# Head products of a fused attention and expert kernel: values stationary in 32-column strips, with a copy and a transpose behind them

**Trace summary.** One profiled execution on the slowest core, in us unless ns is written; L12 is line 12 of the kernel. 1 busy time (PEld: TensorE's weight loads), 2 busy tenths in 40 slices (PEclk: granted clock), 3 DMA queues, 4 the chain that ended last, 5 costly groups with the idle time before them and its releaser, 6 DMA issues.

```text
span 435.0 us, 7952 instructions
## 1 busy us (share of the span) xinstructions
PE 365.3 (84%) x2340; PEld 305.5 (70%) x2341; DVE 268.2 (62%) x790; ACT 155.5 (36%) x293; POOL 154.8 (36%) x146
## 2 busy tenths in 40 slices
PE   3768998897988697948989791999989998999990
PEld 3546978777877686838666370688978797888880
DVE  2746384875778767445666779566656666654261
ACT  1312243343443334313336431545434444433130
POOL 3212111513223151501404685437334242432584
PEclk9655696988999999697999997799999999999997
DMA  4999477454758577395101010412323232310692
GB/s 140 119 275 115 110 106 157 101 113 127 152 142 168 134 140 168 93 215 135 49 29 49 26 49 0 132 52 84 106 82 103 81 98 74 107 46 12 184 289 95
DMA packets 40732, 48.46 MB, mean 111 GB/s; under 512 B 5792, under 2 KB 35876, under 8 KB 40707
## 3 DMA queue, kind: packets, MB, share of 16 engines
q1 hardware_dynamic: 36178, 38.93, 39.7%
q0 software_dynamic: 3456, 8.56, 6.3%
q10 hardware_dynamic: 1072, 0.66, 0.6%
HBM read 21.55 MB, written 12.62 MB: 79 GB/s over the span
## 4 chain that ended last, share of the span: by engine, by line
PE 52%; DMA 19%; DVE 14%; issue 5%; POOL 4%; ACT 3%; POOLq 1%; SPq 1%; DVEq 0%; ACTq 0%
PE ps L1420 19%; DMA stacks<-mx_t 12%; PE ps L1240 8%; PE ps L1226 4%; DMA ctx_s<-in_ctx_t 3%; DMA stacks<-expert_rows 3%; PE ps L1333 3%; DVE jump L1052 3%; PE ps L1204 2%; PE ps L1215 2%; PE ps L1170 2%; PE ps L1471 2%; DVE mx L863 2%; PE ps L1386 2%; POOL x_all L585 2%
## 5 line engine op out<-in xcount | busy, mean ns | idle before, releaser
L1240 PE MATMUL ps<-v_s,probs 128*128 128x96 f32 x512 | 70.0, 292 | 0.0
L863 DVE TENSOR_REDUCE mx<-ps 128x8 f32<-128x1024 f32 x32 | 39.2, 1224 | 44.9 <-PE ps L1215 43.7
L1240 PEld LDWEIGHTS ps<-v_s,probs 128*128 128x128 f32 x512 | 65.8, 207 | 0.8
L558 POOL DMA_INDIRECT expert_rows<-v_s,slot_u x39 | 38.4, 983 | 68.0 <-ACT v_s L762 52.8
L626 ACT ACTIVATE probs<-ps 128x1024 f32<-128x1024 f32 x32 | 32.7, 1023 | 43.6 <-PE ps L1226 43.6
L1226 PE MATMUL ps<-stacks 99*128 99x128 bf16 x256 | 23.1, 243 | 20.7 <-DMA stacks<-mx_t 20.5
L532 POOL DMA_INDIRECT dispatched<-row_s,slot_u x32 | 31.7, 991 | 21.2 <-issue 15.1
L1100 DVE TENSOR_TENSOR probs<-ps,probs 128x256 f32<-128x256 f32 x39 | 16.6, 425 | 31.1 <-ACT probs L755 31.0
L1226 PEld LDWEIGHTS ps<-stacks 99*128 99x128 bf16 x256 | 18.6, 110 | 24.1 <-DMA stacks<-mx_t 18.3
L1420 PE MATMUL ps<-fc_hi,xs_hi 128*128 x78 | 34.3, 440 | 0.0
L1420 PE MATMUL ps<-fc_lo,xs_hi 128*128 x78 | 30.9, 396 | 0.0
(11 more groups left out here) (201 smaller groups left out, 850.0 us busy)
## 6 DMA issues: line engine op xcount, KB each, us to landing
stacks<-work SPq DMA_DIRECT2D x96, 128.0 KB, 4.1
probs<-dispatched SPq DMA_DIRECT2D x39, 129.0 KB, 2.1
fc_s<-in_fc SPq DMA_DIRECT2D x8, 512.0 KB, 4.6
stacks<-expert_rows SPq DMA_DIRECT2D x8, 512.0 KB, 5.7
fc_s<-in_fc SPq DMA_DIRECT2D x8, 256.0 KB, 4.7
xt_all<-xt_grp SPq DMA_DIRECT2D x8, 256.0 KB, 3.9
ctx_s<-in_ctx_t SPq DMA_DIRECT2D x8, 192.0 KB, 4.8
x_all<-in_x SPq DMA_DIRECT2D x1, 1536.0 KB, 10.1
```

The costliest lines, as they stand in the source:

```text
L558: nc.gpsimd.indirect_dma_start(ys, bass.IndirectOffsetOnAxis(dst_u[:, r:r + 1], 0), y_out[:, r, :], None, bounds_check=2 * T - 1, oob_is_e ...
L863: nc.vector.reduce_max(mx[:, 8 * h:8 * h + 8], ps_s, AX_X).then_inc(max_ok, 1)
L1240: last = nc.tensor.matmul(ps_o[:, c:c + NV], probs[:, 2 * j + h, n, :], v_s[:, g.par, j, c:c + NV], start=True, stop=True)
```

**Starting point.**

| what | value |
|---|---|
| time, median of 3 runs | 438.52 us (433.39 to 438.76) |
| time of the profiled execution | 436.76 us |
| span of the profiled execution | 435.0 us |
| busy, share of the span | PE 84%, PEld 70%, DVE 62%, ACT 36%, POOL 36% |
| chain that ended last, by engine | PE 52%, DMA 19%, DVE 14%, issue 5%, POOL 4%, ACT 3% |
| chain that ended last, two of its lines | DMA stacks<-mx_t 12%, PE ps L1240 8% |
| head products (L1240), 512 matmul records | 70.0 us busy |

**Task.**

```python
# x: (16, 128, 256), y = context: (16, 128, 192)
def xattn(x, y, pad_mask, Wq, Wkv):
    q = (x @ Wq.T).reshape(B, N, 16, 16).transpose(0, 2, 1, 3)
    k, v = (y @ Wkv.T).reshape(B, N2, 2, 16, 16).transpose(2, 0, 3, 1, 4)
    attn = jnp.einsum('bhnd,bhmd->bhnm', q * 16 ** -0.5, k)
    attn = softmax(jnp.where(pad_mask[:, None, :, None], attn, -1e9))
    return jnp.einsum('bhnm,bhmd->bhnd', attn, v).transpose(0, 2, 1, 3).reshape(B, N, C)

x = x + tanh(g_xattn) * xattn(layernorm(x), ctx, mask, Wq, Wkv)
x = x + tanh(g_ffn) * ffn(layernorm(x))   # 8 experts, top 2 by a router, and a shared gated layer
```

**Patch.** Before, a head's exponentials (128x128) are the stationary operand and 96 columns of values are streamed past them; the outcome has queries on partitions, heads side by side every 17 columns. Now a head's values, padded to 32 columns (16 values, one column of ones, zeros), are the stationary operand and the 128 columns of exponentials are streamed. Four heads share a block of PSUM columns, each in a strip of 32 partitions. The outcome lies transposed, so ScalarE copies the bank to SBUF (`heads_out`), TensorE transposes its four blocks back (`values_t`), and `attended` waits for that. On TensorE `values_t(0)` stands behind the query projection (`q_done`), and `values_t(1)` behind `max_rows(0, 1)`.

```diff
-VW = HD + 1
+VW = 32
-        v_s = sb("v_s", [P, 2, 2, VW * (HEADS - 1) + NV + 1])
+        v_s = sb("v_s", [P, 2, 2, VW * HEADS])
+        ot_s = sb("ot_s", [P, VW * HEADS])
...
 # ScalarE
+                def heads_out(j):
+                    sa.wait_ge(pv_done, g.n(4, 0, 2 * j + 2))
+                    if not (isinstance(g.i, int) and g.c == 0 and j == 0):
+                        sa.wait_ge(ott_done, g.n(2, 0, j))
+                    nc.scalar.activation(ot_s[:, :], ps_o, ACT.Copy).then_inc(ot_ok, 1)
...
                 if now:
+                    heads_out(0)
                     exp(1, 0)
...
                     nc.scalar.activation(q_pc[:, 1, :], q_rest[:, :], ACT.Copy).then_inc(q2_ok, 1)
+                if now:
+                    heads_out(1)
...
 # VectorE
             def attended(g, j):
-                ve.wait_ge(pv_done, g.n(4, 0, 2 * j + 2))
+                ve.wait_ge(ott_done, g.n(2, 0, j + 1))
...
                 if g.c == -2:
-                    nc.vector.memset(v_s[:, :, :, :], 1.0).then_inc(v_ones_ok, 1)
+                    link(nc.vector.memset(v_s[:, :, :, :], 0.0))
+                    ones = v_s[:, :, :, :].rearrange("p a j (h e) -> p (a j h) e", e=VW)[:, :, HD:HD + 1]
+                    nc.vector.memset(ones, 1.0).then_inc(v_ones_ok, 1)
...
 # TensorE
-                        c = VW * (8 * h + n)
-                        last = nc.tensor.matmul(ps_o[:, c:c + NV], probs[:, 2 * j + h, n, :],
-                                                v_s[:, g.par, j, c:c + NV], start=True, stop=True)
+                        head = 8 * h + n
+                        row, blk = VW * (head % 4), P * (head // 4)
+                        last = nc.tensor.matmul(ps_o[row:row + VW, blk:blk + P],
+                                                v_s[:, g.par, j, VW * head:VW * head + VW],
+                                                probs[:, 2 * j + h, n, :], start=True, stop=True)
                     last.then_inc(pv_done, 1)
+
+                def values_t(j):
+                    pe.wait_ge(ot_ok, g.n(2, 0, j + 1))
+                    for blk in range(4):
+                        last = nc.tensor.matmul(ps_o[:, P * blk:P * blk + P], ot_s[:, P * blk:P * blk + P],
+                                                ident[:, :], is_transpose=True, start=True, stop=True)
+                    last.then_inc(ott_done, 1)
...
                             last = nc.tensor.matmul(ps_b[:, c, :], wq_s[:, k, c, :], xn_t[:, k, :],
                                                     start=k == 0, stop=k == 1)
                     last.then_inc(q_done, 1)
+                if now:
+                    values_t(0)
...
                 if soon:
                     max_rows(0, 1, pos_read)
+                if now:
+                    values_t(1)
```

More of the change, by code:

```diff
@@ L115, in build_program @@
         wq_s = sb("wq_s", [P, 2, 2, P])
-        sb("spare", [P, P])
+        ot_s = sb("ot_s", [P, VW * HEADS])
         wk_s = sb("wk_s", [KC, 2, 2, P])
@@ L217, in build_program @@
         fc2_hi, fc2_lo = over("fc2_hi", "row_s", [P, 2 * E, D]), over("fc2_lo", "fc2_s", [P, 2 * E, D])
-        assert start["row_s"] + 4 * 2 * E * D <= start["spare"] + 4 * P
+        assert start["row_s"] + 4 * 2 * E * D <= start["ot_s"] + 4 * VW * HEADS
         gate_hi, gate_lo = over("gate_hi", "work", [P, 2, ISH]), over("gate_lo", "gate_s", [P, 2, ISH])
@@ L268, in build_program @@
             dst_ok ysc0 ysc1 ysc2 ysc3 y_in0 y_in1 y_added sig_ok out_done
-            fhi_ok flo_ok high_ok low_ok xlo_ok prod_ok hhi_ok f2hi_ok f2lo_ok ahi_ok""".split()
+            ot_ok ott_done fhi_ok flo_ok high_ok low_ok xlo_ok prod_ok hhi_ok f2hi_ok f2lo_ok ahi_ok""".split()
         S = {n: sem(n) for n in names}
@@ L306, in build_program @@
         f2hi_ok, f2lo_ok, ahi_ok = S["f2hi_ok"], S["f2lo_ok"], S["ahi_ok"]
+        ot_ok, ott_done = S["ot_ok"], S["ott_done"]
         xlo_ok, prod_ok, hhi_ok = S["xlo_ok"], S["prod_ok"], S["hhi_ok"]
```

**Predicted.** The prediction took the chain from row maxima through their DMA to the transposed scores, twice a group, as the bound; 438.5 us plus 17.5 lost (14.5, perhaps 1, some 2) gave 456 us, 446 to 466 in 8 of 10 cases.

**Effect.** The edit cost 8.4% of the run time.

| | before | after |
|---|---|---|
| time, median | 438.63 us (433.39 to 440.76) | 474.34 us (470.75 to 476.17) |
| ratio | 1 | 1.084, 95% interval 1.079 to 1.090 |
| time of the profiled execution | 436.76 us | 469.11 us |
| span of the profiled execution | 435.0 us | 467.1 us |
| head products, busy | 70.0 us | 25.4 us |

What follows compares the result with a forecast made beforehand.

Steps and rivals of the forecast that it cites:

- the order: In five inner groups the division waits for values_t(0) behind the query projection: maxima 3.7 us late, DMA 2.9, together 14.5 us.
- TensorE's clock: More idle time may also lower TensorE's clock, with a query projection shown at 3.40 us; no size in the sum.
- the 17.5 us of the forecast: Loss over the attention groups: 14.5 us in five inner groups, perhaps 1 in group 0, some 2 in the last.
- The gain of the products: Overlapping strips halve the one 1.81 us half of head products on the path: 0.9 us less per group.
- 441 us: Other-side case: strips four at once shorten the TensorE-bound groups at the start, VectorE's delay hides behind slow maxima DMAs; no chance given.
- 1 and 2 were forecast: Group 0, without router work, loses perhaps 1 us; the last group, values_t(1) behind a gated projection, some 2 us.

**Why the prediction was wrong: the order was seen, TensorE's clock was left out.**

The changed kernel takes 474.3 us where 456 was forecast (446 to 466), against 438.6 before. The direction was right; the loss is twice the 17.5 us of the forecast. Two causes make it up. The larger is order: VectorE's division was put behind a projection on TensorE, and moving one call to undo this takes back 22.0 of the 35.7 us. The other is TensorE's clock, worth up to 13 us more: with the shorter head products TensorE idles longer and the work behind its waits runs at the lower clock. The step of the forecast that failed is the second: it named the clock and put it at nothing.

**The order, the one large term of the forecast, held.** The forecast said that the division of the first batch would wait for transposes behind the query projection, and that the next maxima, behind it on VectorE, would come 3.7 us late. In the group whose timeline was read they came 4.2 us after the projection's end where it was 0.5: 3.7 us later. Two runs put a price on it. The old kernel, with its old products and only that wait added, took 457.6 us, 4.7% over the 436.8 us measured on the same chip; two executions of it whose clock had not fallen took 450.9 and 453.8, 14 and 17 us over. The changed kernel with only the first transposes moved ahead of the transposed scores, into the wait for a DMA, took 452.3 us, 1.0275 of the kernel before instead of 1.084. So the order costs 14 to 17 us where the clock stays, some 20 in the old kernel's median and 22 to 25 in the changed one (474.3 less 452.3; 1.084 less 1.0275, of 438), and the 17.5 us forecast lie within. One way was not foreseen: the late second norm also holds up ScalarE, whose copy of the norm's rows stands ahead of its next exponentials. In that group these end at 179.38 us, the scores behind the late maxima at 179.33.

**The clock was named and left out of the sum.** The forecast said that idle time may lower TensorE's clock, and counted nothing for it. In the six groups from the first transposed scores of group 1 to those of group 7 the granted clock went from 0.90 to 0.76. The old kernel with the same late division kept 0.89, and the changed one with the order mended had 0.75 to 0.79, so the fall goes with the shorter products and not with the order. The query projection took 3.76 us in four of its six places, where before the change it took 1.95 to 3.76. The window of one such projection in the changed kernel, and the stretch ahead of it, in which TensorE had no work at all (length, then busy us and instructions of PE, PEld, DVE, ACT and POOL, then the clock, the DMA share and GB/s):

```profile
195.00:198.20 3.20, 0.00 (x0) 0.00 (x0) 0.20 (x2) 0.06 (x1) 0.00 (x0) 0.50 0.89 292
199.50:202.80 3.30, 3.30 (x8) 2.50 (x9) 0.00 (x0) 0.89 (x1) 0.00 (x0) 0.50 0.00 0
```

The column ahead of the last two is the clock: 0.50 in both, so the projection ran at 1.2 GHz, behind a wait. This agrees with what the Trainium skill says in "TensorE: Matmul & The Clock Gate", section "What's actually happening": the clock has a throttled default state, and activity releases it.

That the clock matters to the time is shown by adding work. With both transposes moved early the kernel took 450.3 us, 1.0265 of the kernel before; the order was mended and 2.7% stayed. The same kernel with the first batch's products made three times over, so four useless halves more in each group, took 436.0 us, 0.997 of the kernel before: 13 us less by the ratios. Nothing else was altered, and the projection went from 3.76 us to 1.97 in most groups. Of the 12.8 us that the six groups got shorter, 9.1 lie in the stretch from the second batch's transposed scores to the next scores, which holds the projection. With all products made three times (55.1 us of TensorE's busy time, where the old ones took 70.0) it took 432.6 us, 0.989 of the kernel before (0.977 to 1.0005). So the copies and transposes, which stand in both, leave no net cost to be seen once the order is mended and TensorE is busy. Some 4 us of the first gain are one shorter DMA wait in one group, whose cause was not isolated.

**The gain of the products was mis-sized, and worth nothing.** The forecast let the four strips halve the products, 0.9 us of a half's 1.81, and counted some 0.8 us a group as given back. They overlap more than that: the 16 records of a half took 0.64 us where they took 1.98, and all of them 25.4 us where it was 70.0. The Trainium skill gives, in "TensorEngine Tiling (Array Packing)", section "Theoretical Speedup", up to 4 times for 32 columns; here it is 3.1 and 2.8 times, with 128 streamed columns where there were 96, and the second at a mix of both clocks. The forecast gave 441 us to strips that run four at once while VectorE's delay hides behind the maxima's DMA; the strips came near the first, but the delay did not hide. TensorE then waited 2.99 us for VectorE's maxima in that very place, and the saved time became idle time; behind the next half of the products the first half of the keys took 1.81 us in the chain of waits, where it took 0.89 before the change.

**Small terms.** The second division's later start was not in the sum for the inner groups; the stretch that holds it, from the first batch's maxima on TensorE to the next group's transposed scores, grew by 3.4 us in six groups. Moving the second transposes early won 2 us by the medians (450.3 against 452.3), inside the noise, so it was no main cause. Ahead of and behind the six groups 3.2 and 4.4 us were lost where 1 and 2 were forecast, and group 6, with a gated projection instead of the query's, lost 5.1 where nothing was.

**What to carry to other kernels.**

Ask of a shorter TensorE operation what follows it: if it is a wait, the time saved is idle time, and the next matmuls may run at half the clock, as the projections did here; price them at both of the durations that the trace shows, and put the difference in the sum. When a result takes a new way through several engines, look at each engine's program order for what now stands ahead of it; here a call moved by a few lines was worth 22 us, and the 45 us that the products saved on TensorE nothing. To test for the clock, add harmless work into a wait: if the kernel gets faster and the same matmuls behind the wait get shorter at a higher granted clock, the clock was a cause.

**What the runs showed of the hardware that was not expected.**

Useless matmuls made the kernel faster: with the order mended 450.3 us without them (1.0265 of the kernel before), 436.0 (0.997) with two more rounds of the first batch's products, 432.6 with two more of all of them. The last adds work also on the path, and its ratio to the kernel before, 0.989 (0.977 to 1.0005), does not show that it is faster than that.
